# Input rows affinely normalised in row layout on GpSimd and turned by DMA transposes, in one transformer block

### Which function is being tuned?

```python
def xcond(x, latents, shift, scale, ln1_w, ln1_b, ln2_w, ln2_b, Wq, Wkv, Wo):
    x = layer_norm(x, ln1_w, ln1_b)                   # 8 x 750 x 512, the context
    lat = layer_norm(latents, ln2_w, ln2_b)           # 8 x 224 x 512
    lat = lat * (1.0 + scale[:, None, :]) + shift[:, None, :]
    q = einsum('bld,ed->ble', lat, Wq)
    kv = einsum('bld,ed->ble', concatenate((x, lat), axis=-2), Wkv)
    k, v = split(kv, 2, axis=-1)
    ...
    w = softmax(einsum('bhqd,bhkd->bhqk', q * attn_scale, k * attn_scale))
    out = einsum('bhqk,bhkd->bhqd', w, v)
    return einsum('ble,de->bld', out, Wo)
...
    x = x + xcond(ctx_1024, _layernorm(x), cond, cond, ...)
    x = x + ffn(_layernorm(x), clip_x, clip_down, w_gate, w_up, w_down)
```

### What does the change do?

The input rows get their mean, deviation, weight and bias while they are still in row layout, in three operations for each of the eight row tiles of a batch: on GpSimd for batches 1 to 7, on VectorE for batch 0, as the attention starts. For this the weights and biases are scaled as rows, stored to DRAM and loaded again broadcast over 128 partitions (the batch's own pair, lat_affine, at every batch). ScalarE casts a tile to fp16, VectorE subtracts for the low part, and a DMA transpose turns both parts at once into xt, through a ring of two tiles x_parts. TensorE's transposes of the rows and the two passes of ScalarE over their PSUM banks are gone. The 224 query rows come first among the keys, so the halves of the keys are 480 and 494 wide instead of 487 twice, and the last pair of value tiles is split in two instructions. v_hi and v_lo hold three quarters of the heads instead of four. The order tables are written anew, and the probabilities of a step are turned in the queue's list one step later, by number, ahead of the rows.

```diff
 def key_tile(t):
 
-    if t < NCT:
-        return P * t, P if t < NCT - 1 else CTX_END
-    return CTX + QT * (t - NCT), QT
+    if t < LAT:
+        return QT * t, QT
+    return SQ + P * (t - LAT), P if t < NKT - 1 else CTX_END
 
 
 KP = NKT * P
+KX = key_tile(NKT - 1)[0] + QT
+K_SPLIT = key_tile(4)[0]
+VRING = 3
...
-def normalise(nc, t, i):
-
-    ks = key_tile(i)[1]
+def normalise(nc, eng, parts, c, t, i):
+
+    ks, affine = key_tile(i)[1], t["lat_affine" if i < LAT else "ctx_affine"]
     rows = t["rows"][0:ks, i, :]
-    return nc.scalar.activation(rows, rows, ACT.Identity, bias=t["nmr"][0:ks, i:i + 1], scale=t["rstd"][0:ks, i:i + 1])
+    eng.tensor_scalar(rows, rows, t["neg_mean"][0:ks, i:i + 1], t["rstd"][0:ks, i:i + 1], ALU.add, ALU.mult).then_inc(parts, 1)
+    c.wait_ge(parts, 2 * i + 1)
+    eng.tensor_tensor(rows, rows, affine[0:ks, 0, :], ALU.mult).then_inc(parts, 1)
+    c.wait_ge(parts, 2 * i + 2)
+    return eng.tensor_tensor(rows, rows, affine[0:ks, 1, :], ALU.add)
 
...
+def load_lat_affine(sp, t, done, affine_dram, b):
+    sp.dma_start(t["lat_affine"][:], affine_dram[1 + b].partition_broadcast(P)).then_inc(done["lat_loaded"], 16)
+
...
                 load_rows(nc, sp, t["rows"], done["rows_loaded"], x, ctx_1024, 0)
                 sp.dma_start(clips[0:1, 0:1], clip_x.rearrange("(a b) -> a b", a=1)).then_inc(loaded_clip, 16)
                 sp.dma_start(clips[0:1, 1:2], clip_down.rearrange("(a b) -> a b", a=1)).then_inc(loaded_clip, 16)
+                sp.wait_ge(scales_ready, 1)
+                sp.dma_start(affine_dram[0:1], one_rows[:]).then_inc(affine_stored, 16)
+                sp.dma_start(affine_dram[1:1 + B], lat_rows[:]).then_inc(affine_stored, 16)
+                sp.wait_ge(affine_stored, 32)
+                sp.dma_start(t["ctx_affine"][:], affine_dram[0].partition_broadcast(P)).then_inc(done["lat_loaded"], 16)
+                load_lat_affine(sp, t, done, affine_dram, 0)
 
...
+                nc.vector.memset(t["mv"][:], 1.0)
+                c.link(nc.vector.memset(top[:], 0.0))
+                dve.wait_ge(loaded_vec, 16 * 5)
+                nc.vector.scalar_tensor_tensor(lat_rows[:, 0, :], cond_rows[:], 1.0, lat_norm[:, 0, :], ALU.add, ALU.mult)
+                c.link(nc.vector.scalar_tensor_tensor(lat_rows[:, 1, :], cond_rows[:], 1.0, lat_norm[:, 1, :], ALU.add, ALU.mult))
+                nc.vector.tensor_reduce(one_top[:], one_rows[:], AX.XY, ALU.max, apply_absolute_value=True)
+                c.link(nc.vector.tensor_tensor(lat_rows[:, 1, :], lat_rows[:, 1, :], cond_rows[:], ALU.add))
+                c.link(nc.vector.tensor_reduce(top[0:B, E_ACT:E_ACT + 1], lat_rows[:], AX.XY, ALU.max, apply_absolute_value=True))
+                nc.vector.tensor_tensor(top[0:1, E_ACT:E_ACT + 1], top[0:1, E_ACT:E_ACT + 1], one_top[:], ALU.max)
...
-                nc.vector.tensor_scalar(affine[:], affine[:], col(INV + E_ACT), None, ALU.mult).then_inc(scales_ready, 1)
+                nc.vector.tensor_scalar(one_rows[:], one_rows[:], scales[0:1, INV + E_ACT:INV + E_ACT + 1], None, ALU.mult)
+                nc.vector.tensor_scalar(lat_rows[:], lat_rows[:], scales[0:B, INV + E_ACT:INV + E_ACT + 1], None, ALU.mult).then_inc(scales_ready, 1)
...
-                    i = n - (len(jobs) - NKT)
-                    if i == 0:
-                        act.wait_ge(rstd_ready, 1)
-                    if i >= 0:
-                        normalise(nc, t, i)
...
 PE_ORDER = (
-    "V30 P6- K30",
+    "P6- V30 K30",
     "K31 K21 P7-",
     "W0-",
     "W1- V11",
     "V21 P0 V31",
-    "K41 K40 K61 X00+",
-    "V02 P1 K50 X10+",
-    "Q4 X20+ V12 X30+ Q5 K51",
-    "K60 V32 X01+",
-    "P2 Q6 V22 Q7",
-    "X11+ P3 K71 V33",
-    "F0 V03 K00+ K70",
-    "X21+ P4 V23 K10+ X31+",
-    "V13 V00+ Q2+ P5 Q1+",
-    "K11+ V20+ Q0+ V10+ F1 K01+",
-    "K20+ Q3+ V01+ F2",)
+    "K41 K61 K40",
+    "V02 K50 P1",
+    "Q4 K60 V12",
+    "V32 K51 V22",
+    "Q5 P2 Q7 Q6",
+    "V33 K71 P3",
+    "V03 K00+ K70",
+    "V23 P4 K10+ K01+ Q0+ F0",
+    "V13 Q2+ V00+",
+    "P5 K11+ Q1+ V10+ F1 V20+",
+    "Q3+ V01+ K20+ F2",)
 ACT_ORDER = (
-    "V30 K30 O6- |",
-    "O7- N0+ | K31 K21",
-    "N1+ N2+ | N3+",
-    "N4+ N5+ | V11 V21",
-    "V31 | N6+ K41 O0",
-    "K40 K61 X00+ | Y-",
-    "V02 K50 X10+ Q4 | X20+ V12",
-    "X30+ Q5 N7+ | K51 K60 O1",
-    "V32 X01+ | O2 Q6",
-    "V22 Q7 R0 | X11+",
-    "K71 V33 | O3 V03",
-    "R1 K00+ K70 X21+ | O4",
-    "V23 K10+ X31+ V13 | V00+ Q2+",
-    "| Q1+ K11+ V20+ Q0+",
-    "O5 V10+ K01+ R2 | K20+ Q3+",
-    "V01+ |",)
+    "V30 K30 |",
+    "K31 O7- X0+ K21 |",
+    "X1+ | X2+",
+    "| V11 V21",
+    "X3+ X4+ | V31 K41 O0",
+    "Y- K61 K40 | X5+ X6+",
+    "V02 K50 | Q4",
+    "K60 V12 O1 | X7+",
+    "V32 K51 V22 | Q5 O2",
+    "Q7 Q6 | R0",
+    "V33 K71 O3 |",
+    "V03 K00+ | K70 V23 R1",
+    "K10+ K01+ Q0+ | O4 V13",
+    "Q2+ V00+ | O5 K11+ Q1+",
+    "V10+ V20+ R2 | Q3+",
+    "V01+ K20+ | O6",)
 DVE_ORDER = (
-    "D+ F2- V30 |",
-    "O6- K30 O7- |",
-    "K31 K21 W0- |",
-    "W1- G- |",
-    "| V11 V21 V31",
-    "K41 O0 | K40 K61",
-    "H- X00+ V02 K50 | X10+",
-    "Q4 X20+ V12 X30+ Q5 |",
-    "O1 K51 K60 V32 |",
-    "X01+ Q6 O2 A0 | V22 Q7",
-    "B0 X11+ | K71 V33 F0",
-    "A1 O3 V03 | K00+ K70",
-    "X21+ B1 O4 | V23 K10+ X31+",
-    "V13 V00+ Q2+ | T0++ T1++ T2++",
-    "Q1+ K11+ T3++ T4++ T5++ V20+ Q0+ A2 | T6++ V10+ F1 K01+",
-    "T7++ B2 K20+ Q3+ V01+ O5 |",)
-RESIDUAL_AT, STORE_SUM_AT, STORE_NORMED_AT, ROWS_AT = 1, 2, 5, 11
-STORE_W_AT, LOAD_W_AT = (10, 14, 0), (7, 9, 11)
+    "F2- D+ | V30 O6-",
+    "K30 | O7-",
+    "K31 K21 X0+ W0- |",
+    "X1+ W1- G- | X2+",
+    "V11 V21 |",
+    "V31 X3+ X4+ | K41 K61",
+    "O0 H- | K40 V02 K50",
+    "X5+ X6+ Q4 | K60 V12",
+    "O1 X7+ | V32 K51",
+    "V22 Q5 Q7 Q6 O2 A0 |",
+    "B0 | V33 K71",
+    "T0++ A1 | O3 V03 K00+ T1++",
+    "K70 V23 | T2++ T3++ K10+ K01+ Q0+ F0 B1",
+    "T4++ O4 T5++ | V13 Q2+ V00+ A2",
+    "K11+ Q1+ T6++ | V10+ F1 B2 V20+",
+    "T7++ O5 Q3+ V01+ K20+ |",)
+RESIDUAL_AT, STORE_SUM_AT, STORE_NORMED_AT, ROWS_AT = 2, 3, 6, 8
+STORE_W_AT, LOAD_W_AT = (13, 15, 1), (8, 10, 12)
 FIRST_STEP, LAST_STEP = -16, 16 * B + 8
-SPLIT_BY_ACT = "KQVX"
+SPLIT_BY_ACT = "KQV"
 
...
-        v_hi, v_lo = sb("v_hi", [P, 4, NKT, VQ], F16), sb("v_lo", [P, 4, NKT, VQ], F16)
-        xt_hi, xt_lo = sb("xt_hi", [P, 2, C, KP], F16), sb("xt_lo", [P, 2, C, KP], F16)
+        v_hi, v_lo = sb("v_hi", [P, VRING, NKT, VQ], F16), sb("v_lo", [P, VRING, NKT, VQ], F16)
+        xt = sb("xt", [P, 2, 2, C, KX], F16)
+        x_parts = sb("x_parts", [P, 2, 2, D], F16)
...
+                def turn_rows(b, i):
+
+                    sp.wait_ge(xl_done, NKT * b + i + 1)
+                    if b >= 2 and i == 0:
+                        sp.wait_ge(pj_full, freed(*(u for u in use_of if u[0] in "KQV" and u[1] == b - 2)))
+                    k0, ks = key_tile(i)[0], key_tile(i)[1] if i < NKT - 1 else QT
+                    sp.dma_start_transpose(xt[:, b % 2].rearrange("p h c k -> p (h c) k")[:, :, k0:k0 + ks],
+                                           x_parts[0:ks, i % 2].rearrange("k h d -> k (h d)")).then_inc(x_turned[i % 2], 16)
+
                 def load_next_rows(b):
-                    sp.wait_ge(pj_full, freed(("X", b - 1, C - 1, 1)))
+                    sp.wait_ge(xl_done, NKT * b)
+                    load_lat_affine(sp, t, done, affine_dram, b)
                     load_rows(nc, sp, rows, rows_loaded, x, ctx_1024, b)
...
-                    if scored:
-                        turn_probs(ts, 0)
-                        turn_probs(ts, 1)
+                    if 0 <= ts - 1 < 16 * B:
+                        turn_probs(ts - 1, 0)
+                        turn_probs(ts - 1, 1)
+                    for u in words(DVE_ORDER[s].replace("|", " "), b):
+                        if u[0] == "X":
+                            turn_rows(*u[1:])
...
                     pool.wait_ge(seeded, b)
                     row_newton(nc, t, c).then_inc(rstd_ready, 1)
+                    pool.wait_ge(rstd_ready, b)
+                    pool.wait_ge(done["lat_loaded"], 16 * (b + 2))
+                    for i in range(NKT):
+                        normalise(nc, nc.gpsimd, part_normed[b], pool, t, i).then_inc(rows_normed, 1)
...
-                    if kind == "X":
-                        _, _, c, half = u
-                        if b:
-                            pe.wait_ge(rows_normed, NKT * (b - 1) + 4 * half + 4)
-                        base = chunk(half)[0]
-                        for i in range(4 * half, 4 * half + 4):
-                            k0, ks = key_tile(i)
-                            ins = nc.tensor.transpose(bank[:, k0 - base:k0 - base + ks], rows[0:ks, i, c * P:(c + 1) * P], ident[0:ks, 0:ks])
-                    elif kind == "K":
+                    if kind == "K":
                         _, _, p, half = u
-                        pe.wait_ge(pj_free, freed(("X", b, C - 1, half)))
```

(139 more changed lines are left out.)

19 lines of the change are left out of this document (7 added, 12 removed).

### What did one profiled run look like?

The page is one execution under the profiler, slowest core; times in us unless marked ns, Lnnn a source line. Parts: engine busy times, 40 slices in busy tenths (PEclk is TensorE's granted clock), DMA queues, the critical chain, the costliest instruction groups (busy, mean ns, idle before and its releaser), DMA issues. The chain is left out here.

```text
span 1530.6 us, 28844 instructions
## 1 busy us (share of the span) xinstructions
PE 1368.7 (89%) x11485; PEld 927.4 (61%) x11485; DVE 1167.1 (76%) x1919; ACT 1022.0 (67%) x1592; POOL 73.7 (5%) x240
## 2 busy tenths in 40 slices
PE   2597999999999999999999999999999998448788
PEld 2464677667766776677667766776677656324344
DVE  7756788778877887888778877887787767516868
ACT  2636876787678767876788678867886656406771
POOL 0000000100010001000100010001000000000015
PEclk9798999999999999999999999999999999668999
DMA  7015567766676667566756675677564866633032
GB/s 272 7 53 97 96 121 137 135 114 121 137 136 107 118 142 140 108 112 145 137 112 118 140 135 113 117 141 140 109 117 90 168 119 113 120 107 118 10 99 84
DMA packets 493857, 180.13 MB, mean 118 GB/s; under 512 B 468989, under 2 KB 471853, under 8 KB 492701
## 3 DMA queue, kind: packets, MB, share of 16 engines
q1 hardware_dynamic: 493724, 178.29, 57.0%
HBM read 46.92 MB, written 13.89 MB: 40 GB/s over the span
## 5 line engine op out<-in xcount | busy, mean ns | idle before, releaser
L769 ACT ACTIVATE p_parts<-probs,linv 112x974 f16<-112x974 f32 x256 | 278.3, 1105 | 129.1 <-DMA p_t<-p_parts 111.7
L902 DVE SCALAR_TENSOR_TENSOR p_parts<-probs,linv,p_parts 112x974 f16<-112x974 f32 x256 | 305.3, 1228 | 31.6 <-ACT p_parts L769 31.2
L761 ACT ACTIVATE probs<-sc,nbias,scales 112x974 f32<-112x974 f32 x256 | 295.2, 1160 | 44.1 <-DVE p_parts L902 39.6
L891 DVE TENSOR_REDUCE mx<-sc 112x2 f32<-112x1948 f32 x128 | 279.6, 2185 | 56.9 <-PE sc L701 53.5
L641 PE MATMUL pj<-wkv_hi,xt_hi 128*128 128x256 f16 x1024 | 281.6, 275 | 0.0
L642 PE MATMUL pj<-wkv_lo,xt_hi 128*128 128x256 f16 x1024 | 281.2, 275 | 0.0
L643 PE MATMUL pj<-wkv_hi,xt_lo 128*128 128x256 f16 x1024 | 280.9, 274 | 0.0
L641 PE MATMUL pj<-xt_hi,wkv_hi 128*128 128x487 f16 x512 | 191.1, 373 | 1.2 <-DVE xt_lo L867 0.8
L642 PE MATMUL pj<-xt_lo,wkv_hi 128*128 128x487 f16 x512 | 190.6, 372 | 0.0
L643 PE MATMUL pj<-xt_hi,wkv_lo 128*128 128x487 f16 x512 | 189.9, 371 | 0.0
L716 PE MATMUL ob<-p_t,v_hi 128*64 128x224 f16 x2048 | 163.4, 264 | 13.4 <-DMA p_t<-p_parts 7.1
(11 more groups left out here) (172 smaller groups left out, 2175.3 us busy)
## 6 DMA issues: line engine op xcount, KB each, us to landing
rows<-in_ctx SPq DMA_DIRECT2D x8, 1280.0 KB
kv_raw<-in_L_xcond_Wkv SPq DMA_DIRECT2D x4, 1024.0 KB, 9.0
p_t<-p_parts SPq DMA_TRANSPOSE x256, 4.6
rows<-in_x SPq DMA_DIRECT2D x8, 448.0 KB
x_res<-in_x SPq DMA_DIRECT2D x8, 448.0 KB, 3.8
x_scratch<-x_res SPq DMA_DIRECT2D x8, 448.0 KB, 4.3
xn_scratch<-x_res SPq DMA_DIRECT2D x8, 448.0 KB, 4.2
rows<-xn_scratch SPq DMA_DIRECT2D x8, 448.0 KB, 5.2
```

The lines of the kernel that those rows point to most:

```text
L761: nc.scalar.activation(probs[0:QT, a, :].rearrange("q (n k) -> q n k", n=2), sc[0:QT, a, :, 0:KH], ACT.Exp, bias=nbias[0:QT, a:a + 1], sca ...
L769: nc.scalar.activation(p_parts[0:QT, a, 0, 0:KEYS], probs[0:QT, a, :], ACT.Copy, scale=linv[0:QT, a:a + 1]).then_inc(p_hi_done, 1)
L891: nc.vector.tensor_reduce(mx[0:QT], sc[0:QT, :, :, 0:KH], AX.XY, ALU.max).then_inc(mx_ready, 1)
L902: nc.vector.scalar_tensor_tensor(p_parts[0:QT, a, 1, 0:KEYS], probs[0:QT, a, :], linv[0:QT, a:a + 1], p_parts[0:QT, a, 0, 0:KEYS], ALU.mul ...
```

### How fast was the old version?

| what | value |
|---|---|
| median of three runs | 1525.33 us |
| the profiled execution, its own time | 1532.38 us |
| its span in the profile | 1530.6 us |
| TensorE busy | 1368.7 us (89%) |
| VectorE busy | 1167.1 us (76%) |
| ScalarE busy | 1022.0 us (67%) |
| GpSimd busy | 73.7 us (5%) |
| DMA queue of the transfers | 57.0% of 16 engines |

### What did the forecast say?

TensorE was taken to bound the steady attention; -44 us from its transposes and waits plus 15 us at the start gave -29 us, so 1496 us, range 1474 to 1520.

### What happened to the run time?

The edit cost 5.7% of the run time.

The changed kernel takes 1611.72 us (median of four runs, 1608.6 to 1612.98) against 1525.26 us: ratio 1.0568, 95% interval 1.0552 to 1.0584, so it is slower by 86 us. The profiled execution's span is 1609.7 us against 1530.6 us. The profiled execution of the kernel before was itself 7 us over its median (1532.38 us), so the spans differ by 79.1 us only; where these 7 us lie is not known, so a difference between one of its stages and that of another run is uncertain by as much.

A forecast was written before the change was run, and what follows sets the result against it.

The forecast's parts named there:

- TensorE bounds the steady part: Steady attention: TensorE busy 194.98 of 200 us; removing row transposes and waits saves 59 us at most, 44 us counted.
- GpSimd's operations fit: Attention batches: 24 GpSimd operations of 512 columns take 41 us of some 150, spread over eight steps.
- GpSimd's price: Row normalisation in the attention: each GpSimd operation on 512 columns was taken at 1.69 us.
- The strongest way to the other side: Attention steps: GpSimd slows VectorE by a fifth, or added transposes delay the probabilities'; no gain, 1540 us; slower 0.10.
- The transposes of the rows in the queue: Attention's DMA queue: eight more half-width transposes a batch beside 32 landing in 4.6 us, keeping part of the gain.
- The start costs 15 us: Before the first scores: normalising, splitting and turning batch 0's rows moves them out by about 15 us.
- four rounds of about 4: At the start: batch 0's rows split and turned in pairs through a ring of two, each round about 4 us.
- 3 given back: Weight stage at the start: ScalarE's normalisations no longer stretch it, which gives back 3 us.

### Why was the prediction wrong?

The forecast was 1496 us, 29 us faster, with slower at 0.10. The kernel became 86 us slower.

**The main cause** is two disturbances of the attention's pipeline, of about equal size, where one of them was held unlikely and the other was not in the sum at all. First, GpSimd's row operations lock VectorE out: with GpSimd's three operations per row tile cut to a single one on 8 columns, and nothing else changed, the kernel took 1554.6 us, 57.1 less, and VectorE's busy time fell from 1248.8 to 1182.3 us. Second, the loads of the next rows stand ahead of the transposes of the probabilities at a bad place: moved from step 8 of a batch back to step 11, where they stood before the change, they gave 1560.0 us, 51.7 less (8.4 of it in the start, where it is the place of VectorE's measurements of these rows, moved with them, that counts), with nothing left out of the computation. Both edits together gave 1504.8 us, the sum of the two gains to 2 us. The runs with GpSimd idle leave work out; the only one of these runs that computes everything, 1560.0 us, is still 36 us slower than the kernel before.

A batch of the attention is 16 steps; the interval of a step is the time from its maxima of the scores to those of the next one. Point by point:

- *TensorE bounds the steady part, so its transposes and their waits, 59 us at most and 44 us likely, come off.* Right in kind, once nothing disturbs, and near in size: with GpSimd idle and the loads at step 11 the stretch from the first maxima of scores to the last took 1170.5 us, against 1213.1 in the profiled execution before the change, 42.6 less. That execution was a long one; by the medians (18.6 us less in all, the start 17.5 longer, what follows the attention 4.1 shorter) it would be 32.0. So the gain lies between 32 and 43 us. In the changed kernel the stretch took 1270.1.
- *GpSimd's operations fit, since 41 us are spread over eight steps of a batch of 150 us.* This is the step that failed. The count of busy time was fair (GpSimd has 34 us more a batch: 312.6 less 73.7, over seven), but the question was what runs beside them. While a GpSimd operation of 1.27 us reads and writes SBUF, VectorE's tensor_scalar of two columns takes 1.24 us instead of 0.17, its subtraction of two SBUF tiles 1.7 instead of 0.69. The lengths add up to 66.5 us of VectorE in seven batches, and they fall where they hurt: in step 3 of batch 4 seventeen VectorE operations stand without a gap between one step's maxima and the next, among them the one that releases the high parts of the probabilities. The interval of step 3 was 14.9 us with GpSimd's work and 9.5 without. That is 5.4 of the 8.3 us that a batch gained.
- *GpSimd's price, 1.69 us an operation.* The row that it was read from had the lock in it. In the last stage of the kernel before, 14 of these 16 operations took 1.68 to 1.76 us, each beside a tensor_scalar of VectorE that itself took 1.43 us instead of 0.48; the last two, with none beside them, took 1.27 and 1.26. Two engines that are both longer side by side than alone were on record before the change.
- *The strongest way to the other side: GpSimd slows VectorE by a fifth beside it, 8 us a batch, or the added transposes delay those of the probabilities; then the start alone counts, 1540 us.* The first mechanism was right, and so was its size: VectorE grew by 9.5 us a batch, and the kernel by 8.2 (57.1 over seven). Its chance of 0.10 was too low, and its 1540 us too near, since 57 us are 13 more than the gain of 44 that they were set against. The diff showed that both engines would work on tiles in SBUF at the same time.
- *The transposes of the rows in the queue.* They were held to take part of the gain. With GpSimd idle and the loads at step 11 they are all still there, the DMA engines are 81% busy in the steady stretch, and TensorE is the limit. They were not the problem. What was, the order tables' move of the loads by three steps and the 512 KB of lat_affine (the weights and biases of the query rows) added to them, was shown in the diff and put at nothing. This is the second step that failed. Behind 2,460 KB of loads a transpose of the probabilities lands after up to 12.8 us instead of 8.4; p_parts, the buffer that it reads, has one place for each head of a step, and TensorE stood 5.3 us in the step looked at. Behind loads at step 11 nothing was lost: the interval of step 13 grew by 1.8 us and that of step 14 shrank by 1.7. Step 10, of 8.3 us, took 15.2 with the loads of step 8 ahead of it. Without the 512 KB, at the same place, the kernel took 1584.6 us, 27.1 less. The Trainium skill, "DMA: Bandwidth & Descriptors", section "Queues, rings and completion order", says that each DMA engine takes a ring's descriptors in order; the late landings behind the loads agree with that, although no run here separates order from bandwidth.
- *The start costs 15 us.* It cost 26.2. The terms named for it (15 us of operations, four rounds of about 4, 3 given back, less the 7.4 from the first transpose to the first projection before) come to some 21, not 15; but only two of the rounds stand ahead of the first projection, which began 16.1 us later (91.6 instead of 75.5). The 15 us of batch 0's operations on VectorE were right: cutting them brought the first scores from 134.8 to 119.8 us. What was not seen comes behind it: 8.4 us because VectorE waits 12.4 us for batch 1's rows, in order to measure them, ahead of work that batch 0 needs. With the loads and the measurements moved back it waits for the same rows until the same time (109.9 us), but has split four units of batch 0's projections by then, and the first scores come at 126.4 us: what counts here is the place of the measurements in VectorE's list. 2.8 us are left for the ring of two tiles and all else, not taken apart. Of these 26.2 us the 8.4 are in the 51.7 above.

The clock belongs to the gaps and is no cause of its own. In this view of the kernel after, PE busy comes first and the granted clock follows the five engines; the stretch ahead of the gap, then the one that begins as it ends:

```profile
870.00:884.00 14.00, 13.50 (x148) 10.62 (x146) 11.62 (x21) 7.28 (x14) 0.00 (x0) 1.00 0.95 257
...
893.00:899.00 6.00, 5.17 (x34) 3.49 (x35) 4.08 (x8) 4.02 (x8) 0.00 (x0) 0.72 0.70 151
```

After TensorE has been idle for 5.3 us, it works for a while at 1.2 GHz of its 2.4 (mean 0.72). With the gaps gone (GpSimd idle and the loads at step 11) the same 11,228 matmuls kept it busy for 1324.4 us instead of 1356.3: up to 32 us of the loss were passed on in this way, by both disturbances.

What stays open: whether a GpSimd that writes without reading would leave VectorE alone, how the 27 us of the 512 KB divide between bytes and timing, and the 2.8 us of the start. None of them was tried.

### What carries over to other kernels?

An idle GpSimd is not free room: before SBUF-to-SBUF work goes there, list the VectorE operations that will run beside it, and count each tensor_scalar, and each operation with two SBUF inputs, as waiting for up to a whole GpSimd instruction. Before you take a price from a row, look at what ran beside it: if the same operation has two lengths in one trace, ask which neighbour makes the difference. When a diff rewrites an order table, price every transfer that changes its place against the buffer that the transfers behind it release: here three steps were worth 51.7 us, more than the 32 to 43 us that TensorE's transposes gave back. A pipeline of equal steps shows both at once, if the interval from step to step is compared position by position, and with a batch in which the suspect is absent.

### What did the runs show of the hardware?

GpSimd's fp32 operations on 512 columns took 1.26 to 1.27 us with two tensors and 0.76 us with a tensor and two per-partition scalars where nothing held them up, and up to 2.21 and 2.84 us beside VectorE. In the last stage of the kernel before, the operation with two tensors took 1.68 to 1.76 us beside a tensor_scalar of VectorE, and 1.26 to 1.27 us without one. The wait goes both ways, instruction by instruction, so an operation of VectorE on two columns (1.24 us) can cost more than an undisturbed one on 512 (0.69 us).
